# A decoder layer on one core: query projection moved into channel mix, matrices quantised in pieces during attention

### What is the reference?

```
# channel mix (the second half of the RWKV block)
xn = layernorm(x, ln2_g, ln2_b);  xx = time_shift(xn)
xk = xn * f_tmk + xx * (1 - f_tmk);  xrr = xn * f_tmr + xx * (1 - f_tmr)
kk = square(relu(xk @ fWk.T))
x = x + sigmoid(xrr @ fWr.T) * (kk @ fWv.T)
# cross attention, tgt = layernorm of the sum so far
q = tgt @ Wq.T;  k = ctx @ Wk.T;  v = ctx @ Wv.T
out = softmax(where(mask, q k^T / 4, -inf)) v @ Wo.T
# feed-forward: matrices rounded to 127 levels by column or row
hidden = gelu(round16(x) @ round8(W_in) + b_in)
out = round16(hidden) @ round8(W_out) + b_out
```

### Which lines change?

The projection stage is gone. Channel mix projects the queries of group g-1 while it works on group g, and runs two steps more at its end; hidden products and output products alternate chunk by chunk, through rings of four chunks in place of eight; the reciprocal root of a group's variance is a power on GpSimd. The split of the channel-mix weights into high and low parts moves to GpSimd during time mix, in four pieces that pass through two buffers of time mix. Only the first two sequences' rows are loaded before attention; attention loads the third ahead of the maxima's rows of the first, and then the others, the context values and both raw matrices. The matrices are quantised in attention in 16 pieces of 128x256, two a sequence, and the input matrix is transposed in attention's last sequence, with ScalarE copying it out. The loops of channel mix are unrolled. Some semaphores are merged, and buffers of the first stages share memory.

The diff, cut to its core (of replaced functions the new side alone):

```diff
+def inverse_root(pool, out, in_, minus_half, chain, at):
+    pool.wait_ge(chain.linked, at)
+    pool.tensor_tensor(out, in_, minus_half, ALU.pow).then_inc(chain.rooted, 1)
...
+        raw_z, raw_num = z[:].rearrange("p c t -> p (c t)"), whole(num)
+        pieces = [("fWk", slice(k, k + 1), raw.rearrange("p (k n) -> p k n", k=1)) for k, raw in enumerate((raw_z, raw_num))]
+        pieces += [("fWv", slice(k * HC // 2, (k + 1) * HC // 2), raw.rearrange("p (k n) -> p k n", k=HC // 2))
+                   for k, raw in enumerate((raw_z, raw_num))]
...
+            @block.sync
+            def _(sp):
+                for n, (source, at, raw) in enumerate(pieces):
+                    if n >= 2:
+                        sp.wait_ge(s["w_lo"], n - 1)
+                    sp.dma_start(raw, dram[source].rearrange("(k p) n -> p k n", p=P)[:, at, :]).then_inc(s[f"w_in{n % 2}"], 16)
+                sp.dma_start(c_wr[:], dram["fWr"].rearrange("(k p) n -> p k n", p=P)).then_inc(s["wr_in"], 16)
+                sp.wait_ge(s["wr_in"], 16)
...
+                for n, (source, at, raw) in enumerate(pieces):
+                    parts = c_wk if source == "fWk" else c_wv
+                    pool.wait_ge(s[f"w_in{n % 2}"], 16 * (n // 2 + 1))
+                    pool.tensor_copy(parts[0][:, at, :], raw).then_inc(s["w_hi"], 1)
+                    pool.wait_ge(s["w_hi"], n + 1)
+                    pool.tensor_tensor(parts[1][:, at, :], raw, parts[0][:, at, :].bitcast(F32), ALU.subtract).then_inc(s["w_lo"], 1)
...
+                    if isinstance(g, int) and g == 0:
+                        dve.wait_ge(s["w_lo"], len(pieces))
                     dve.tensor_tensor(num[:], ratio[:], sequences(ps_v), ALU.mult).then_inc(s["rv"], 1)
...
+RING = 4
+READY = 2
...
+        ps_t, ps_r, ps_h = ([m.ps(f"c_ps_{n}{c}") for c in range(2)] for n in "trh")
+        ps_o = [m.ps(f"c_ps_o{c}", [P, 2, C]) for c in range(2)]
...
+                def query_root(g):
+                    inverse_root(pool, q_small[:, 5, tiles(g)], q_small[:, 2, tiles(g)], minus_half, chain,
+                                 start + NORM_LINKS + GROUP_LINKS * g + VARIANCE_LINKS)
+                def step(g):
+                    for half in range(2):
+                        pool.tensor_tensor(two(xs, g, half), two(xs, g, half), two(x1s, g, half), ALU.add).then_inc(s["sum"], 1)
+                    if within(g + 1):
+                        difference(g + 1)
+                    if within(g - 1):
+                        query_root(g - 1)
+                pool.wait_ge(s["ones"], 2)
+                difference(0)
+                step(0)
+                pool.wait_ge(s["diff"], 2 * CC)
+                for b in range(READY):
+                    pool.memset(k_first[b][MASK_ROW:ALL_ROWS, :, :], 1.0).then_inc(s["ones"], 1)
+                    pool.wait_ge(s["ones"], 2 * b + 3)
+                    pool.memset(q_first[b][MASK_ROW:MASK_ROW + 1, :, :], 1.0).then_inc(s["ones"], 1)
+                    pool.wait_ge(s["ones"], 2 * b + 4)
+                for g in range(1, G):
+                    step(g)
...
+                def query_high(g):
+                    wait_stored(act, g)
+                    for c in range(CC):
+                        wait(act, s["q"], g, CC, c)
+                        act.activation(q_parts[g % 2][:, 0, c], ps_t[c][:], ACT.Copy).then_inc(s["q1"], 1)
+                def query_middle(g):
+                    for c in range(CC):
+                        wait(act, s["q_rest"], g, CC, c)
+                        act.activation(q_parts[g % 2][:, 1, c], q_rest[:, c], ACT.Copy).then_inc(s["q2"], 1)
+                def query_normalise(g):
+                    act.wait_ge(chain.linked, start + NORM_LINKS + GROUP_LINKS * (1 + g))
+                    for j in range(GT):
+                        n = g * GT + j
+                        if j == 0:
+                            wait(act, s["turned"], g, CC, CC - 1, back=1)
+                        act.activation(yhat[:, j:j + 1, :], xs[:, n:n + 1, :], ACT.Identity, bias=q_shift[:, n:n + 1],
+                                       scale=q_rstd[:, n:n + 1]).then_inc(s["yhat"], 1)
+                def first_chunk(g):
+                    wait(act, s["turned"], g, CC, 0)
+                    wait(act, s["q"], g, CC, CC - 1, back=1)
+                    act.activation(y_t[:, 0, :], ps_t[0][:], ACT.Copy).then_inc(s["y_t0"], 1)
+                def step(g):
+                    if within(g - 2):
+                        query_high(g - 2)
+                    for k in range(HC + 1):
+                        if within(g):
+                            if k == 4:
+                                gate(g)
+                            if k < HC:
+                                relu(g, k)
+                            if k > 0:
+                                high(g, k - 1)
+                        if k == 1 and within(g + 1):
+                            affine(g + 1)
+                        if k == 2 and within(g - 2):
+                            query_middle(g - 2)
+                        if k == 5 and within(g - 1):
+                            query_normalise(g - 1)
+                        if k == 6 and within(g + 2):
+                            normalise(g + 2)
                     if within(g + 1):
+                        mixed_parts(g + 1)
+                    if within(g - 1):
+                        first_chunk(g - 1)
                 normalise(0)
+                affine(0)
+                mixed_parts(0)
                 normalise(1)
+                for g in range(G + 2):
+                    step(g)
...
+                def query_factors(g):
+                    msum, var, vpe, t, _, _, _ = (q_small[:, i, tiles(g)] for i in range(7))
+                    wait(dve, s["stats"], g, GT, GT - 1)
+                    variance(chain, dve, stats[:, tiles(g), :], msum, var, vpe, t)
+                def query_factors_rest(g):
+                    msum, _, vpe, t, _, rstd, shift = (q_small[:, i, tiles(g)] for i in range(7))
+                    chain.wait_root()
+                    refine(chain, dve, rstd, t, vpe)
+                    chain.link(dve.scalar_tensor_tensor(shift, msum, -0.5, rstd, ALU.mult, ALU.mult))
+                def query_rest(g):
                     for c in range(CC):
                         wait(dve, s["q1"], g, CC, c)
                         wait(dve, s["q3"], g, CC, c, back=1)
+                        dve.tensor_tensor(q_rest[:, c], ps_t[c][:], q_parts[g % 2][:, 0, c], ALU.subtract).then_inc(s["q_rest"], 1)
+                def query_low(g):
+                    wait_stored(dve, g)
                     for c in range(CC):
                         wait(dve, s["q2"], g, CC, c)
                         wait(dve, s["q_rest"], g, CC, c)
+                        dve.tensor_tensor(q_parts[g % 2][:, 2, c], q_rest[:, c], q_parts[g % 2][:, 1, c], ALU.subtract).then_inc(s["q3"], 1)
+                def second_chunk(g):
+                    wait(dve, s["turned"], g, CC, 1)
+                    wait(dve, s["q"], g, CC, CC - 1, back=1)
+                    dve.tensor_copy(y_t[:, 1, :], ps_t[1][:]).then_inc(s["y_t1"], 1)
+                def squared(g, k):
+                    wait(dve, s["relu"], g, HC, k)
+                    dve.tensor_tensor(square[:, k % RING, :], square[:, k % RING, :], ps_h[k % 2][:], ALU.mult).then_inc(s["square"], 1)
+                def low(g, k):
+                    wait(dve, s["hi"], g, HC, k)
+                    wait(dve, s["square"], g, HC, k)
+                    wait(dve, s["used"], g * HC + k, back=RING)
+                    dve.tensor_tensor(squares[1][:, k % RING, :], square[:, k % RING, :],
+                                      squares[0][:, k % RING, :].bitcast(F32), ALU.subtract).then_inc(s["lo"], 1)
+                def step(g):
+                    if within(g - 1):
+                        gates(g - 1)
+                    if within(g - 2):
+                        query_rest(g - 2)
+                    for k in range(HC + 1):
+                        if within(g):
+                            if k < HC:
+                                squared(g, k)
+                            if k > 0:
+                                low(g, k - 1)
+                        if k == 0 and within(g - 1):
+                            finish(g - 1)
+                        if k == 1 and within(g - 1):
+                            query_factors(g - 1)
+                        if k == 3 and within(g - 2):
+                            query_low(g - 2)
+                        if k == 4 and within(g - 1):
+                            query_factors_rest(g - 1)
+                        if k == 5 and within(g + 1):
+                            mix(g + 1)
+                    if within(g + 1):
+                        mixed_rest(g + 1)
+                    if within(g - 1):
+                        second_chunk(g - 1)
+                mix(0)
+                mixed_rest(0)
```

(175 more changed lines are left out.)

561 lines of the change are left out of this document (186 added, 375 removed).

### Where does the old version spend its time?

The page is one execution under the profiler, slowest core; times in us unless marked ns, Lnnn a source line. Parts: engine busy times, 40 slices in busy tenths (PEclk is TensorE's granted clock), DMA queues, the critical chain, the costliest instruction groups (busy, mean ns, idle before and its releaser), DMA issues. The chain is left out here.

```text
span 965.4 us, 14774 instructions
## 1 busy us (share of the span) xinstructions
PE 786.4 (81%) x5192; PEld 601.3 (62%) x5200; DVE 693.6 (72%) x1112; ACT 551.5 (57%) x867; POOL 128.4 (13%) x100
## 2 busy tenths in 40 slices
PE   4743999999739999999996766599989975984898
PEld 3632888888527788887786333366666642442897
DVE  1361799999867776776774593778887845995797
ACT  1444899987526544455531544255555543775994
POOL 2000000000021022221022980000000002330000
PEclk9975999999969999999998779599999996998899
DMA  9834000000020000000001759446566000000012
GB/s 240 174 62 50 1 1 1 1 1 1 0 98 1 1 1 0 0 0 0 0 0 52 183 118 229 113 83 117 101 121 123 9 2 6 1 0 0 22 66 88
DMA packets 48728, 49.88 MB, mean 52 GB/s; under 512 B 16315, under 2 KB 44987, under 8 KB 46779
## 3 DMA queue, kind: packets, MB, share of 16 engines
q1 hardware_dynamic: 48675, 49.18, 23.2%
HBM read 33.37 MB, written 15.40 MB: 51 GB/s over the span
## 5 line engine op out<-in xcount | busy, mean ns | idle before, releaser
L866 PE MATMUL c_ps_h<-c_xk,c_wk 128*128 128x512 f32 x384 | 97.7, 404 | 18.9 <-DVE c_xk L805 9.5
L1257 DVE TENSOR_REDUCE a_top<-a_ps_s 128x4 f32<-128x480 f32 x128 | 78.2, 652 | 28.3 <-PE a_ps_s L1339 26.8
L866 PEld LDWEIGHTS c_ps_h<-c_xk,c_wk 128*128 128x128 f32 x384 | 69.8, 191 | 44.6 <-DVE c_square L831 20.8
L874 PE MATMUL c_ps_o<-c_wv,c_squares 128*128 128x256 f32 x768 | 94.2, 284 | 0.0
L1238 ACT ACTIVATE a_probs<-a_ps_p 120x512 f32<-120x512 f32 x128 | 70.1, 590 | 40.6 <-PE a_ps_p L1353 40.4
L874 PEld LDWEIGHTS c_ps_o<-c_wv,c_squares 128*128 128x128 f32 x768 | 92.7, 192 | 0.1
L1685 PE MATMUL o_ps<-w_out,o_hi 128*128 128x256 f32 x256 | 63.6, 289 | 15.9 <-DVE o_lo L1653 15.8
L1339 PE MATMUL a_ps_s<-k_pack,q_pack 97*128 97x120 bf16 x512 | 52.7, 232 | 26.9 <-DVE a_top L1257 14.2
L758 ACT ACTIVATE c_square<-c_ps_h 128x512 f32<-128x512 f32 x64 | 38.3, 598 | 60.9 <-PE c_ps_h L866 58.2
L1339 PEld LDWEIGHTS a_ps_s<-k_pack,q_pack 97*128 97x128 bf16 x512 | 35.8, 104 | 49.9 <-issue 23.8
L1685 PE MATMUL o_ps<-w_out,o_lo 128*128 128x256 f32 x256 | 62.6, 286 | 0.0
(11 more groups left out here) (261 smaller groups left out, 1808.0 us busy)
## 6 DMA issues: line engine op xcount, KB each, us to landing
q_parts<-p_q_parts SPq DMA_DIRECT2D x48, 128.0 KB, 3.8
q_pack<-q_parts SPq DMA_DIRECT2D x16, 384.0 KB, 5.1
xs<-in_x SPq DMA_DIRECT2D x4, 1024.0 KB, 13.6
q_pack<-q_parts SPq DMA_DIRECT2D x16, 256.0 KB, 5.9
out<-xs SPq DMA_DIRECT2D x16, 256.0 KB, 2.2
k_parts<-s_k_parts SPq DMA_DIRECT2D x12, 240.0 KB, 7.7
k_pack<-k_parts SPq DMA_DIRECT2D x16, 180.0 KB, 5.4
q_pack<-q_parts SPq DMA_DIRECT2D x16, 128.0 KB, 6.1
```

Of the source, the lines that this page charges most:

```text
L866: last = pe.matmul(ps_h[h % 2][:], w_k[w_part][:, k, h * P:(h + 1) * P], k_parts[x_part][:, k, :], start=(n == 0 and k == 0), stop=(n == l ...
L874: last = pe.matmul(banks[j // 2][:, (j % 2) * C:(j % 2 + 1) * C], acts[:, k, j * P:(j + 1) * P], weight[:, k, :], start=(n == 0 and k == 0 ...
L1257: dve.tensor_reduce(top[:, tile, quad * 4:quad * 4 + 4], ps_s[n % 2][:, 0:4 * S2].rearrange("p (h s) -> p h s", h=4), AX.X, ALU.max, negat ...
```

### How fast was the old version?

| | before |
|---|---|
| median of 3 executions | 966.0 us (963.84 to 966.41) |
| profiled execution, its own time | 967.2 us |
| profiled span | 965.4 us |
| TensorE busy | 786.4 us (81%) |
| VectorE busy | 693.6 us (72%) |
| ScalarE busy | 551.5 us (57%) |
| GpSimd busy | 128.4 us (13%) |

### What did the forecast say?

TensorE was taken to bound channel mix, nothing steadily the projection. The two stages' -14, about 4 each for the weight split and attention's start, and -7 at the boundary made net -13: 953 us, between 934 and 969.

### What happened to the run time?

New time over old: 1.0105, so slower.

The changed kernel took **975.8 us** (median of 4 executions, 971.86 to 983.99) against 966.2 us of the kernel before beside it (963.84 to 967.55): a ratio of **1.0105, 95% interval 1.0059 to 1.0151**. It is slower. The profiled execution took 971.86 us; its span is 970.0 us, against 965.4.

What follows compares the result with a forecast made beforehand.

Steps and rivals of the forecast that it cites:

- attention's start costs 4 us: At attention's start the third sequence's rows wait for memsets (longer of a pair 3.51 us), maxima's rows queue behind: about 4 us.
- the counter-case: VectorE's in-order bursts stall TensorE about 4 us a group, attention loses 10 to GpSimd quantisation: about 975 us; slower 0.12.
- -14 us for channel mix and projection: Sum for the two stages: -81 -5 -4 +39 +25 +12 = -14, where -81 is the projection stage going.
- -7 for the last microseconds before attention: Old stage boundary after 606 us (last query parts, input matrix copies, quantisation) leaves the path: -7, an estimate.
- +39 of moved products: The projection's TensorE work moves into channel mix: 50.23 x 0.78 = 39 us at full clock.
- -5 of idle time saved: Of 12 us that TensorE idles inside channel mix, 5 go, as hidden and output products alternate.
- +12 of VectorE's order: In channel mix, VectorE's query work shares one order with squares feeding TensorE, and transposed queries share banks: about 12 us.
- the 25 of the drain: After channel mix's last group, gates, factors, normalising, products, three parts and stores add about 25 us, an estimate.
- The start: At the start of channel mix the weight split leaves VectorE, saving 4 us of the first 20.
- The small cost that did not come: time mix: GpSimd's weight split ends near 120 us, some 4 us after VectorE reaches the product that waits for it.

### Why the kernel got slower where a gain was forecast

**The main cause.** The move itself paid: channel mix and projection together fell from 336.9 to 309.8 us, 27.1 us. Attention behind it grew from 185.4 to 218.4 us, 33.0 us, and that made the kernel slower. Two parts of the change did most of it, and both were taken out on the chip. With rows for the first four sequences in place when attention starts, as before the change (the third and fourth sequence used the rows of the first two, and their own were not loaded), the kernel took 964.8 us, 11.0 less than the 975.8 of the change; with the two reductions for the matrices' scales left out it took 961.9, 13.9 less; with both it took 952.5, 23.3 less, and 0.9845 [0.9804, 0.9885] of the kernel before. In the traces each was 10 us of attention, and both together 19.9. These variants leave work out, so they show where the time went and are no kernels to use.

**The step that failed: "attention's start costs 4 us".** The prediction saw that the third sequence's rows wait for memsets and that maxima queue behind them, and priced that as one memset pair. The opening lost 20.4 us: the first store of maxima came 2.5 us later after the stage's start, and the fourth 17.9 us later after the first. For the third sequence alone the price was not far off: the first product that needs stored maxima started 16.2 us into the stage in place of 12.7. What the sum left out is the chain behind it. GpSimd does the fourth slot's memsets after its first copy of the values, that copy waited 9.52 us for its transfer, and so the fourth sequence's load was issued at 603.67 us, 21.4 us into the stage; TensorE stood still for 7.37 us. Then 1,680 KB of values and 1,024 KB of matrix went out around the fifth load and the next maxima, which cost waits of 3.82 and 3.29 us. With all loads left in, putting the memsets first took 9.9 us off the gap between the first and the fourth store, and the kernel then took 967.9 us. Putting the fifth load ahead of the values as well, and the matrix later, made it 960.7 us; there, a 24 KB store of maxima, issued behind the 1,680 KB of values, held up TensorE for 5.12 us. The Trainium skill ("DMA: Bandwidth & Descriptors", section on queues, rings and completion order) says that each DMA engine consumes a ring's descriptors in order; the trace of that run agrees, with this 24 KB store, whose reader went on 12.8 us after its issue. TensorE's mean granted clock was 0.66 over the 54.6 us to the fourth store (0.71 over 34.3 us before).

**Left out of the sum: the scales.** Quantisation appeared only in the sentence on how the forecast could fail, at 10 us and on GpSimd. The size was right and the engine was not. GpSimd's passes cost nothing: steps that hold them take 10.6 us like those without. The 10.3 us are on VectorE, whose 2.27 us reduction and four small steps stand in one order with the maxima that free the two score banks. The step takes 13.3 us, TensorE then waits 2.71 us, and the next step runs at a mean granted clock of 0.74 and takes 13.0. That happens once for each matrix; without the reductions these steps took 10.6 us at a granted clock of 1.00. GpSimd's part of the counter-case falls with this, and so does its other half: TensorE's stalls in channel mix were 2.7 us a group, not 4, and that stage did not lose. That the counter-case named about 975 us and 975.8 were measured is luck. Its sum does not come out either: stalls of 4 us in eight groups are 20 us more than the 12 that the forecast had counted, and with 10 for attention that makes about 983.

**Right, and under-sized: the two stages.** Forecast were -14 us for channel mix and projection, and -7 for the last microseconds before attention, -21 in all; measured were -27.1. Term by term, from the traces: the stretch from the first product to the last output product grew by 36.9 us (231.8 to 268.7), where +39 of moved products, -5 of idle time saved and +12 of VectorE's order made +46. The moved products were sized right: TensorE was busy for 27.5 us more in this stretch (222.3 to 249.8), and for another 12.3 us in the drain behind it, where the products for the last queries lie. But these 12.3 us were counted twice, in the 39 and in the 25 of the drain. Idle time was not saved: it grew from 9.5 to 18.9 us, of which 18.8 are waits for the low part of the squares, so that -5 and +12, together +7, came out as +9.4. The drain took 27.7 us (forecast 25), in place of the 88.9 from the last output product to attention's start before (81 + 7). The start gained 2.8 us (forecast 4).

**The small cost that did not come: time mix.** The weight split on GpSimd was to hold up VectorE by 4 us, ending near 120 us. It ended at 98.1 us: the passes of 128x1024 took 1.04 us for a copy and 2.4 to 3.2 for a subtraction, and the product that waits for them started at 112.23. Time mix grew by 1.6 us.

**The sum again.** Forecast -13. The two stages with their boundary came 6 us better, time mix 2.4 better, attention 29 worse; preparing was 3.6 us shorter, which is not the change's (time mix began between 78.6 and 84.5 us in seven traces with the new preparation, at 82.1 before). That gives the +4.6 us of the traces. The forecast of 953 us is about what the kernel took without the two losses, 952.5 us; that is luck in part, since attention was still 13 us longer there than before, where 4 were forecast, and the two stages and time mix were better than forecast by about as much.

**Still open.** With both losses taken out attention is 13 us longer than before. 4.6 of them are two small casts of VectorE beside memsets, which that variant brought on itself: in the changed kernel they took 0.18 us each. 6.0 lie between the first and the fourth store of maxima, where TensorE waited 3.15 us for the fifth sequence's rows and 3.05 for the maxima behind them, both queued behind the values; no run loaded the values in another stage. Executions of the changed kernel spread from 971.86 to 983.99 us at granted clocks of 0.916 to 0.899, and only the shortest was traced. One trace, of the longest execution with four sequences in hand, has a mean granted clock of 0.95 in each of the six stretches of 32 us that hold TensorE's waits of 2.38 us in channel mix, and that stage took 316.9 us there in place of 309.8. The run that cut those waits to 1.4 us spread over 6.4 us, but the one with the memsets first, which kept them, over 5.7; that settles nothing.

### What carries over to other kernels?

When a stage is removed, list what it had made ready for the next stage (here four sequences' rows, memset slots, quantised matrices), and price each item where it now stands: follow the first load back through every engine order and queue that it depends on, not only the one instruction in front of it. A stage that runs at an even pace on two shared banks has no room for a single 2.5 us instruction on the engine that frees them; cut such an instruction as small as the steps around it, or place it where nothing follows. Small transfers that a product waits for go ahead of large ones, whatever the large ones are for. The runs here show what these mistakes cost; a reduction cut into pieces, and a small store ahead of the large load, were not tried.

### What did the runs show of the hardware?

- A memset of one partition by 4,096 elements held GpSimd for 3.51 us, and four partitions by 1,920 for 1.69 us; a pass over 128x256 took 0.48 or 0.85 us. In these rows the time goes by the elements of a partition, not by the number of partitions.
- A VectorE cast of 128x32 took 0.18 us alone and 3.30 us beside that memset, and ended with it, while a subtraction with two inputs took 0.19 us beside the same memset. The Trainium skill ("SBUF — State Buffer", section "Who interferes with whom") says that casts can take a port pair which VectorE shares with GpSimd, and that a two-input operation contends only with a GpSimd instruction that reads; the trace agrees with both, at 3.30 and 0.19 us. In the changed kernel the same subtraction took 0.43 us beside a GpSimd copy of 0.40 us, which reads.
- In a wait of 2.71 us TensorE's granted clock fell: the 13.0 us of the step that holds it had a mean of 0.74, with the lower level of 1.2 GHz from 664 to 670 us, and four score products took 0.58 us where they take 0.38 at 2.4 GHz. Over the two steps TensorE idled 2.5 us longer and was busy 2.6 us longer than without the reduction, which thus cost about twice its own 2.27 us.
